# A two-layer graph network on one core: order of the sync queue's step, buffers of the first phase, and windows of 64 nodes

## The diff under test

The window of nodes shrinks from 128 to 64 columns. In the sync engine's step of the first pass the store of the filtered rows comes first, and the spread of distances is issued one step earlier against its use. In the first phase the input ring grows from 4 to 8 tiles, the engines' lags grow by a step, and the transposes write PSUM in node order, so that VectorE's copy into `acc` is contiguous. The four tables of the second pass are loaded one at a time between the row stores of the middle phase, whose hidden layer gets a buffer of its own. The diff, cut:

```diff
+WIDE = 64
-        hot = cut_up(work, 18 * B, 2)
+        hot = cut_up(work, 18 * B, 2, T * WIDE)
-        x_in = cut_up(work, 0, 4)
+        x_in = cut_up(work, 0, 8)
+        hidden = cut_up(work, 0, 2)
...
             def edges_0(s, u):
+                if live(s, 5, NB):
+                    b, k = s - 5, (u - 5) % 2
+                    wait(sp, filtered, b + 1)
+                    sp.dma_start(filt_dram[bass.ds(b, 1)].rearrange("a p c -> (a p) c"), fo[k]).then_inc(filt_out[k], 16)
                 if live(s, 0, NB):
                     r = u % 4
                     wait(sp, e_copied, s - 3)
                     wait(sp, e_turned, s - 3)
                     sp.dma_start(eb[r], edge[bass.ds(s, 1)].rearrange("a p c -> (a p) c")).then_inc(e_in[r], 16)
-                if u % 2 == 1 and live(s, -7, NB):
-                    wait(sp, z1_done, s + 1)
-                    spread(s + 7, u // 2)
-                if live(s, 5, NB):
-                    b, k = s - 5, (u - 5) % 2
-                    wait(sp, filtered, b + 1)
-                    sp.dma_start(filt_dram[bass.ds(b, 1)].rearrange("a p c -> (a p) c"), fo[k]).then_inc(filt_out[k], 16)
+                if u % 2 == 0 and live(s, -6, NB):
+                    wait(sp, z1_done, s)
+                    spread(s + 6, (u // 2 + 3) % 4)
...
-            for tile, dram in tables:
-                sp.dma_start(tile, dram).then_inc(tables_in, 16)
+            table_turns = [NG * i // len(tables) for i in range(len(tables))]
             for j in range(NG):
                 sp.wait_ge(b_norm, j + 1)
                 sp.dma_start(h1_dram[...], mb[j % 2][:]).then_inc(h1_out[j % 2], 16)
+                if j in table_turns:
+                    tile, dram = tables[table_turns.index(j)]
+                    sp.dma_start(tile, dram).then_inc(tables_in, 16)
...
-                turn(bank[s % 4], lambda t: mb[k][:, t * P:(t + 1) * P]).then_inc(a_turned, 1)
+                for t in range(T):
+                    last = nc.tensor.transpose(in_edge_order(bank[s % 4][:])[:, t, :], mb[k][:, t * P:(t + 1) * P], ident[:])
+                last.then_inc(a_turned, 1)
...
-                        last = nc.tensor.matmul(bank[6][:, 0:P], mb[k][:, t * P:(t + 1) * P],
-                                                hot[k][:, t * P:(t + 1) * P], start=(t == 0), stop=(t == T - 1))
+                        last = nc.tensor.matmul(bank[6][:, 0:WIDE], mb[k][:, t * P:(t + 1) * P],
+                                                hot[k][:, t * WIDE:(t + 1) * WIDE], start=(t == 0), stop=(t == T - 1))
...
-                    wait(dve, a_norm, s - 3)
+                    wait(dve, a_norm, s - 5)
```

More of the change, by code:

```diff
@@ L64, in program @@
     NN = NG * B
-    AW = NN + P + 1
+    AW = NN + WIDE + 1
     NC = NB * T
@@ L164, in program @@
         tables_in = sem("tables_in")
-        xa_in, xb_in = sems("xa_in", 4), sems("xb_in", CHUNKS)
+        xa_in, xb_in = sems("xa_in", 8), sems("xb_in", CHUNKS)
         a_mv, a_rstd, a_shift, a_norm, a_turned, a_acc, a_log, a_newton = (sem("a_" + n) for n in (
@@ L208, in rows @@
             return tile[:].rearrange("p (t f) -> p t f", t=T)
-        node_row, cap_column = bank[7][:, 0:P], bank[7][:, P:P + 1]
+        node_row, cap_column = bank[7][:, 0:WIDE], bank[7][:, WIDE:WIDE + 1]
         def one_hot(engine, tile, places):
-            return engine.tensor_tensor(rows(tile), node_row.unsqueeze(1).to_broadcast([P, T, P]),
-                                        places.rearrange("p a t -> p (a t)").unsqueeze(2).to_broadcast([P, T, P]), ALU.is_equal)
+            return engine.tensor_tensor(tile[:].rearrange("p (t n) -> p t n", t=T), node_row.unsqueeze(1).to_broadcast([P, T, WIDE]),
+                                        places.rearrange("p a t -> p (a t)").unsqueeze(2).to_broadcast([P, T, WIDE]), ALU.is_equal)
         def in_edge_order(tile):
@@ L231, in group_of @@
         def group_of(j):
-            return x_in[j % 4] if j < NG else held[:, (j - NG) * B:(j - NG + 1) * B]
+            return x_in[j % 8] if j < NG else held[:, (j - NG) * B:(j - NG + 1) * B]
         def x1_of(g):
@@ L239, in _ @@
         def _(sp):
-            for s in range(NG + 3):
+            for s in range(NG + 7):
                 if s == 1:
@@ L244, in _ @@
                 if live(s, 0, NG):
[L245 to L248, removed]
+                    wait(sp, a_norm, s - 7)
+                    sp.dma_start(x_in[s % 8], x_rows[s]).then_inc(xa_in[s % 8], 16)
+                if live(s, 7, NG):
+                    j, k = s - 7, (s - 7) % 2
                     wait(sp, a_norm, j + 1)
@@ L261, in edges_0 @@
                     sp.dma_start(eb[r], edge[bass.ds(s, 1)].rearrange("a p c -> (a p) c")).then_inc(e_in[r], 16)
-                if u % 2 == 1 and live(s, -7, NB):
-                    wait(sp, z1_done, s + 1)
-                    spread(s + 7, u // 2)
-                if live(s, 5, NB):
-                    b, k = s - 5, (u - 5) % 2
-                    wait(sp, filtered, b + 1)
-                    sp.dma_start(filt_dram[bass.ds(b, 1)].rearrange("a p c -> (a p) c"), fo[k]).then_inc(filt_out[k], 16)
-            for r in range(4):
+                if u % 2 == 0 and live(s, -6, NB):
+                    wait(sp, z1_done, s)
+                    spread(s + 6, (u // 2 + 3) % 4)
+            for r in range(3):
                 spread(2 * r, r)
@@ L368, in norm, with square, bell, first_bells @@
                 return last
-            for s in range(NG + PRE + 2):
-                if live(s, 2, NG + PRE):
-                    j, k = s - 2, s % 2
+            def square(b, r):
+                wait(act, spread_in[r], fills(b, 2 * r, 8, 16))
+                nc.scalar.activation(basis[r], basis[r], ACT.Square, bias=neg_mu[:]).then_inc(squared, 2)
+            def bell(b, r):
+                wait(act, squared, b + 2)
+                nc.scalar.activation(basis[r], basis[r], ACT.Exp, scale=-GAMMA).then_inc(based, 2)
+            def first_bells():
+                act.wait_ge(bias_ready, 1)
+                square(0, 0)
+                bell(0, 0)
+                square(2, 1)
+            for s in range(NG + PRE + 3):
+                if s == NG + 8:
+                    first_bells()
+                if live(s, 3, NG + PRE):
+                    j, k = s - 3, (s - 3) % 2
                     wait(act, a_shift, j + 1)
@@ L381, in _ @@
                     near_rstd(s % 4, a_log, a_rstd, s)
[L383 to L389, removed]
             def edges_0(s, u):
@@ L420, in edges_0 @@
                     nc.scalar.activation(mb[k][:], mb[k][:], ACT.Relu).then_inc(relu0, 1)
-            act.wait_ge(bias_ready, 1)
             for k in range(2):
                 act.wait_ge(h0_out[k], landed(NG, k, 2))
-            square(0, 0)
-            bell(0, 0)
-            square(2, 1)
             pipeline(act, NB, 4, edges_0, 8)
             act.wait_ge(win0, NB)
-            for k in range(2):
-                act.wait_ge(filt_out[k], 16 * NB // 2)
             for s in range(NG + 4):
@@ L436, in _ @@
                     wait(act, b_mlp, s - 1)
-                    nc.scalar.activation(fo[s % 2], bank[s % 2][:], ACT.Relu, bias=c01[:]).then_inc(b_relu, 1)
+                    nc.scalar.activation(hidden[s % 2], bank[s % 2][:], ACT.Relu, bias=c01[:]).then_inc(b_relu, 1)
                 if live(s, 4, NG):
@@ L557, in _ @@
                     wait(pe, b_x1, j - 1)
-                    nc.tensor.matmul(bank[2 + k][:], w02[:], fo[k], start=True, stop=True).then_inc(b_mlp, 1)
+                    nc.tensor.matmul(bank[2 + k][:], w02[:], hidden[k], start=True, stop=True).then_inc(b_mlp, 1)
                 if live(s, 2, NG):
@@ L581, in edges_1 @@
                     b, k = s - 3, (u - 3) % 2
-                    window = bank[6][:, 0:P]
+                    window = bank[6][:, 0:WIDE]
                     wait(pe, hot1, b + 1)
                     wait(pe, acc1, b)
-                    nc.tensor.matmul(window, ones_bf[0:1, :], ones_bf[0:1, :], start=True, stop=False)
+                    nc.tensor.matmul(window, ones_bf[0:1, :], ones_bf[0:1, 0:WIDE], start=True, stop=False)
                     halves = hot[k].bitcast(BF16).rearrange("p (t w two) -> p t w two", t=T, two=2)
@@ L592, in edges_1 @@
                         last = nc.tensor.matmul(window, scan_rows[k][:, t * P:(t + 1) * P],
-                                                hot[k][:, t * P:(t + 1) * P], start=False, stop=(t == T - 1))
+                                                hot[k][:, t * WIDE:(t + 1) * WIDE], start=False, stop=(t == T - 1))
                     last.then_inc(win1, 1)
@@ L666, in find_bad @@
                 link(V.scalar_tensor_tensor(bad, flat_place, 0.0, bad, ALU.is_lt, ALU.add))
-                V.scalar_tensor_tensor(bad, flat_place, float(P - 1), bad, ALU.is_gt, ALU.add).then_inc(bad_ready, 1)
+                V.scalar_tensor_tensor(bad, flat_place, float(WIDE - 1), bad, ALU.is_gt, ALU.add).then_inc(bad_ready, 1)
```

(33 more changed lines are left out.)

## The program it belongs to

```python
h = relu(layernorm(x))
aggr = segment_sum(relu(h[src] + edge_attr), dst)                  # first pass
x = x + relu(((1 + eps) * h + aggr) @ W1 + b1) @ W2 + b2
h = relu(layernorm(x))
bf = exp(-gamma * (dist[:, None] - muk) ** 2)
bf = ssp(ssp(bf @ W1 + b1) @ W2 + b2)                              # ssp: softplus - log 2
msg = h[src] * edge_attr * bf * cut(dist)
node_h = segment_prod(msg, dst)                                    # second pass
x = x + ssp(node_h @ W3 + b3)
```

## Where the time went without the edit

| | us |
|---|---|
| median of three runs | 4924.49 |
| the profiled execution: time, span | 4947.99, 4946.2 |
| busy in the span: PE, DVE, ACT, POOL | 3654.6, 3475.0, 2958.3, 3202.9 |
| first pass, 150 to 2700 us: PE, DVE, ACT, POOL busy of 2550 | 1966.3, 1852.0, 1539.7, 1474.6 |
| second pass, 2795 to 4870 us: PE, DVE, ACT, POOL busy of 2075 | 1527.5, 1392.5, 1208.6, 1570.3 |
| the row store on the chain between the passes, at 2724.74 us | 13.63 |
| median from issue to landing: filtered-rows store, edge load, spread of distances | 4.5, 4.0, 5.1 |

### Its profile

One profiled execution on the slowest core, in us unless ns is written; L12 is line 12 of the kernel. 1 busy time (PEld: TensorE's weight loads), 2 busy tenths in 40 slices (PEclk: granted clock), 3 DMA queues, 4 the chain that ended last, 5 costly groups with the idle time before them and its releaser, 6 DMA issues.

```text
span 4946.2 us, 81431 instructions
## 1 busy us (share of the span) xinstructions
PE 3654.6 (74%) x18246; PEld 2485.0 (50%) x18246; DVE 3475.0 (70%) x6016; ACT 2958.3 (60%) x6313; POOL 3202.9 (65%) x3383
## 2 busy tenths in 40 slices
PE   2777777777777777777778677777777777777776
PEld 1344444444444444444444366666666666666664
DVE  7677777777777777777778766666666666666666
ACT  6666666555656666565656655555555555555555
POOL 7666666565666666665650477777777777777776
PEclk9899999999999999999999788888888888888888
DMA  6455555555555555555554333333333333333333
GB/s 199 153 176 171 170 165 168 161 169 169 170 170 170 167 163 172 164 171 164 170 165 149 140 106 105 104 106 106 105 104 106 106 104 105 105 105 104 105 106 101
DMA packets 334534, 694.83 MB, mean 140 GB/s; under 512 B 79472, under 2 KB 80496, under 8 KB 333808
## 3 DMA queue, kind: packets, MB, share of 16 engines
q1 hardware_dynamic: 225648, 472.55, 29.3%
q0 software_dynamic: 106640, 219.17, 17.0%
q10 hardware_dynamic: 2160, 2.31, 0.1%
HBM read 565.01 MB, written 128.71 MB: 140 GB/s over the span
## 4 chain that ended last, share of the span: by engine, by line
POOL 32%; DMA 23%; PE 23%; issue 13%; DVE 5%; SPq 2%; ACT 1%; DVEq 1%; POOLq 0%; ACTq 0%
POOL work L312 32%; DMA filtered_edges<-work 22%; PE bank L520 7%; PE bank L528 5%; PE bank L539 5%; PE bank L510 4%; DVE work L748 3%; PE bank L488 2%; SPq L254 2%; DVE stats L634 1%; DMA work<-in_x_rows 1%; ACT message L366 0%; DVE mean_var L649 0%; DVEq L702 0%; DMA h<-message 0%
## 5 line engine op out<-in xcount | busy, mean ns | idle before, releaser
L312 POOL DMA_INDIRECT held<-h,src_i x1592 | 1505.0, 945 | 967.5 <-DVE message L776 473.3
L312 POOL DMA_INDIRECT work<-h,src_i x1664 | 1579.6, 949 | 520.3 <-issue 506.9
L488 PE MATMUL bank<-ident,work 128*128 128x128 f32 x4992 | 906.6, 312 | 563.0 <-ACT message L468 562.9
L466 ACT ACTIVATE work<-work,cut_start 128x128 f32<-128x128 f32 x1664 | 648.4, 390 | 874.8 <-DMA work<-h,src_i 862.7
L488 PEld LDWEIGHTS bank<-ident,work 128*128 128x128 f32 x4992 | 675.0, 160 | 923.5 <-ACT message L468 463.8
L396 ACT ACTIVATE work<-work 128x1024 f32<-128x1024 f32 (+1 forms) x418 | 440.2, 1053 | 1010.6 <-DVE work L753 1010.6
L539 PE MATMUL bank<-work,w 128*128 128x512 f32 x832 | 476.9, 657 | 549.6 <-DVE work L748 549.6
L748 DVE SCALAR_TENSOR_TENSOR work<-bank,c12m,work 128x512 f32<-128x512 f32 x416 | 309.7, 745 | 698.0 <-DMA filtered_edges<-work 698.0
L861 DVE TENSOR_TENSOR bank<-bank,work 128x512 f32<-128x512 f32 x416 | 291.0, 700 | 582.3 <-PE bank L488 574.4
L520 PEld LDWEIGHTS bank<-work,message 128*128 128x128 f32 x3328 | 507.8, 228 | 330.6 <-issue 282.1
L468 ACT ACTIVATE message<-work,cut_rest 128x128 f32<-128x128 f32 x1664 | 641.9, 386 | 0.0
(11 more groups left out here) (95 smaller groups left out, 4336.7 us busy)
## 6 DMA issues: line engine op xcount, KB each, us to landing
work<-in_dist_rows SPq DMA_DIRECT2D x208, 512.0 KB, 5.1
work<-in_edge SPq DMA_DIRECT2D x416, 256.0 KB, 4.0
filtered_edges<-work SPq DMA_DIRECT2D x416, 256.0 KB, 4.5
work<-filtered_edges SPq DMA_DIRECT2D x416, 256.0 KB
work<-h,src_i POOLq DMA_INDIRECT x1664
held<-h,src_i POOLq DMA_INDIRECT x1592, 3.9
h<-message SPq DMA_DIRECT2D x50, 256.0 KB, 2.0
work<-in_x_rows SPq DMA_DIRECT2D x25, 256.0 KB, 3.8
```

The lines of the kernel that those rows point to most:

```text
L312: pool.indirect_dma_start(out=tiles(b)[:, t * P:(t + 1) * P], out_offset=None, in_=table, in_offset=bass.IndirectOffsetOnAxis(ap=src_i[:, ...
L466: nc.scalar.activation(start_rows[k][:, t * P:(t + 1) * P], ga[u][:, t * P:(t + 1) * P], ACT.Copy, scale=cut_start[:, bass.ds(s * T + t, 1)])
L488: last = nc.tensor.transpose(out_bank[:, t * P:(t + 1) * P], tile_of(t), ident[:])
```

## On the chip

The edit saved 12.0% of the run time.

The changed kernel takes 4329.99 us (median of four runs; 4329.13 to 4333.68) beside 4920.78 us for the kernel before (four runs): a ratio of 0.8801, 95% interval 0.8785 to 0.8816. The profiled execution took 4329.91 us with a span of 4328.1 us.

What follows compares the result with a forecast made beforehand. With the store's wait gone from the first pass, GpSimd's gathers were to bound the kernel at 5.2 us a batch. Sum: 4924 - 420 (first pass) - 25 (between the passes and first phase) = about 4480 us, range 4370 to 4590 us.

Steps and rivals of the forecast that it cites:

- the store's wait: First pass, VectorE at line 748: waits of 1.77 us a batch for the filtered-rows store should vanish with the store first.
- GpSimd's gathers become the limit: First pass: GpSimd's four gathers a batch, with issue gaps and landing waits, take 5.1 us and become the limit.
- VectorE's pace without waits: First pass: VectorE, at 4.44 us a batch when nothing holds it, could go at about 4.1 us.
- The shorter one-hot: First pass, VectorE: one-hots go from 0.68 us at 512 columns to an estimated 0.35 us at 256.
- the sum for the first pass: First pass: pace from 6.25 to 5.2 us, 1.0 us a batch less over some 410 batches, about 420 us.
- the 15 us forecast for the first phase: Phase before the first pass: the deeper first phase gives perhaps 15 us.
- denser transfers: First pass: closer batches mean denser transfers, so the pace was put at 5.2 us, above the gathers' 5.1 us.
- Between the passes 10 us: Between the passes: a row store of 13.6 us behind the four tables goes, saving some 10 us.
- The second pass was to keep its time: Second pass: already bound by the same gathers, it keeps its 2,075 us; smaller one-hots buy nothing there.
- The other side: Denser transfers slow store and gathers, the store wait returns in full, ending near 4950 us; chance of slower 0.03.

## Looking back

### Why the direction was right and the size too small

**The main cause, shown.** In the kernel before, the sync engine issued the store of the filtered rows behind the edge load and, at every second batch, behind a 512 KB spread of distances, and VectorE could not write the next filtered rows (line 748) until the store had freed their buffer. This closed a loop of 12.35 us over two batches: 3.87 us from the first write into the buffer to the product, 3.40 us until the store was issued, 5.08 us until the buffer was free. GpSimd, whose gathers need 5.0 us a batch, was held back by it through the full ring. With the store put first and nothing else changed, the kernel took 4343.73 us instead of 4934.13, a gain of 590.4 us, beside 590.8 us for the whole change in its own comparison. With the store only moved ahead of the spread it took 4354.14 us (one run). With everything changed but the order and lead of the sync engine's step (and windows of 128 columns) it took 4910.89 us, 0.6% less than before.

**Right: what bounded, and what takes over.** The forecast had the store's wait vanish and GpSimd's gathers become the limit. Line 748 waited 698.0 us before, and the same operation waits for no store now, while GpSimd's gathers follow each other with 0.3 us of issue between them. VectorE's pace without waits was put at 4.1 us a batch; it is 4.12 us where it runs free. The shorter one-hot was put at 0.35 us and takes 0.42, and the windows bought nothing: with 128 columns again the changed kernel took 4334.25 us.

**Wrong: the sum for the first pass.** It read "I put the pace at 5.2 us: 1.0 us a batch less over some 410 batches, about 420 us". With the 15 us forecast for the first phase, the last window matmul of the pass should have come some 435 us earlier; it came 604.8 us earlier (2104.8 instead of 2709.6 us). This gap of 170 us is the whole miss: the median came 150 us below the forecast of 4480 us, and the execution profiled before was itself 27 us longer than the median of the kernel before. Two things were mis-sized in that term.

First the pace. 5.1 us had been worked out from GpSimd's rows of a stalled stretch, waits for landing included, and 0.1 us was added for denser transfers. At 210 GB/s instead of 168 the waits for landing did not grow but shrank, from 22.5 us for 320 gathers to 8.5 us for 402, and the pace is 4.98 us. At 0.22 us for 410 batches this is about 90 us of the gap.

Second, and not in the sum at all, the lead. Pace times batches lets the pass begin where VectorE begins it, at about 130 us. But GpSimd gathers from 11.6 us on, and before the change it ran ahead until the ring of 26 batches was full, and stood for 473.3 us. When it issued its last gather, VectorE still had 132.5 us of gathered batches to work through; in the changed kernel it is 8.9 us. Once VectorE can go at 4.12 us, it uses this stock up and then follows GpSimd, so the pass ends when 416 batches at 5.0 us have passed since 11.6 us, plus the tail of one batch: 11.6 + 416 x 5.0 = 2092 us, measured 2095.9 for the last gather. Counted from VectorE's first operation instead, 416 batches at 4.98 us would have ended at 132.6 + 2072 = about 2204 us, 100 us after the measured end. (Both together are 20 us more than the gap, because 6.25 us a batch, read from one stretch, was a little above the 6.16 us of the whole pass.) The trace of the kernel before held the answer: its last gather less its ring waits, 2577.1 - 473.3 = 2103.8 us. With 6 batches gathered ahead instead of 18 the changed kernel shows it from the other side: VectorE began 26.7 us sooner, and yet the last gather came 32.4 us later, and the kernel took 4362.02 us (on another chip), since GpSimd had waited 35.29 us for the first phase to store the rows that it gathers.

**Right, at small size.** Between the passes 10 us were forecast; 9.1 us went from the last window matmul to the first gather of the second pass. With the store first alone, and so the old middle phase, this stretch took 84.8 us, and with the whole change 76.9 us, so some 8 us belong to the changed middle phase (the tables loaded between the row stores, the hidden layer's own buffer). Windows of 128 columns leave it at 78.0 us. The second pass was to keep its time; from its first gather to the end 4.2 us went. The 15 us of the first phase were there, VectorE adds its first messages at 134.40 instead of 151.82 us, but they were counted into an end that GpSimd sets: with the store first and the old first phase the last gather came only 4.5 us later.

**The other side.** The feared return of the store wait under denser transfers did not come: where VectorE follows GpSimd, the DMA engines were busy 0.68 of the time instead of 0.55 before, and the gathers kept 944 ns each.

### What to carry to other kernels

When a change takes a stall off a consumer that works behind a deep ring, do not multiply a pace by batches from the consumer's start: take the producer's own timeline, its first start, its last, and the time that it stood because the ring was full, and subtract. A store that frees a small buffer belongs in front of large prefetches in its queue; here even one place, ahead of the spread, was nearly all of it (4354.14 us in one run, against 4343.73 us with the store first and 4934.13 us before). And the busiest engine of the page need not be the limit: the Trainium skill ("Perfetto Trace Analysis", section "Identifying the Most-Contended Engine") has one optimize the engine with the highest occupancy first, but here ScalarE and GpSimd had the lowest shares before (60% and 65%, beside 74% for TensorE and 70% for VectorE), and GpSimd set the limit once the stall was gone. Of each 1.25 us from one gather to the next 0.3 us is not counted as busy.

### What the runs showed of the hardware that was not expected

With the old order of the sync queue, load, spread and then store, the rest of the change took 5022.56 us with windows of 64 columns (one run) and 4910.89 us with 128: windows of half the width were slower. The trace of the slower one in stretches around one stall (us, busy of PE, PEld, DVE, ACT, POOL, granted clock, DMA share, GB/s):

```profile
1003.00:1006.50 3.50, 0.03 (x1) 0.00 (x0) 0.84 (x2) 0.00 (x0) 1.28 (x2) 0.83 0.98 356
1006.50:1008.60 2.10, 2.04 (x4) 0.99 (x4) 2.10 (x5) 1.03 (x2) 0.06 (x1) 0.50 0.06 22
1008.60:1010.40 1.80, 1.80 (x10) 1.80 (x9) 1.80 (x4) 1.80 (x4) 1.50 (x2) 0.50 0.13 34
1010.40:1012.40 2.00, 2.00 (x6) 0.86 (x6) 1.54 (x4) 1.57 (x3) 1.39 (x3) 0.56 0.14 35
```

TensorE had stood idle for 3.5 us; when it starts again the granted clock is 0.50, that is 1.2 GHz, for about 5.5 us. In the kernel before, after 3.1 us of idle time, it was 0.50 for about 3.4 us (1006.60 to 1010.00 us) and back at 1.00 from 1010.00 on. The transposes for which the edge load waits, and behind it the store, run in this slow stretch, and the store goes out 4.85 us after its product (1009.20 to 1014.05 us) where it was 3.40 us in the kernel before. That the clock is the cause was not tried apart. The Trainium skill ("TensorE: Matmul & The Clock Gate", section "Part 1: The HAM clock gate") says that an idle TensorE falls to half its clock and that activity restores it; the rows agree.

The recorded time of VectorE's operations is not always what an operation costs. In the kernel with the store first alone, line 748 is recorded with 1.10 us at 1003.43 us, where its median is 0.75 us, but the next one starts 4.44 us later, at 1007.87, just as in the kernel before from one batch to the next without a stall. In this stretch distances between starts could be trusted, durations could not.
